# Sampling kernel: own strip stored by phases, signs as a seventh plane, smaller loads for each pair

### What does this kernel compute?

```python
def reference(x, ...):                # x: (32, 16, 64, 64) float32
    x = _L0_conv_ref(x, ...)          # patch and window attention
    x = _L1_conv_ref(x, ...)          # the part that the change touches
    x = _L2_conv_ref(x, ...)          # conv, relu, conv, plus input
    return _L3_conv_ref(x, ...)       # the same again

def _L1_conv_ref(x, W_ref, b_ref, W_ws, b_ws):
    off = conv3x3(x, W_ref) + b_ref   # 4 fields of (y, x) offsets per channel and pixel
    offs = concat([off, 0, 2.0 - off])           # 9 places: field, centre, mirrored field
    samp = _grid_sample_zeros(x, base + offs)    # bilinear
    scr = samp.transpose(3, 4, 0, 1, 2).reshape(B, H, W, C, 9)
    return einsum('bhwck,ck->bhwc', scr, W_ws).transpose(0, 3, 1, 2) + b_ws + x
```

### What does the change do?

Four edits. `own` keeps its lines by phase, so that each of the four stores of the strip writes one contiguous run per image; the residual loads and the image loads, which want lines in order, become 6 instead of 1 per unit and 8 instead of 2 per pair. The signs become plane 6 of `planes` and leave with the same store as the other planes, where 4 more stores wrote them in line order; the pair's sign load puts them in order in 32 loads of 2 KB where 8 loads of 8 KB did. The offset stage's input lines come in halves, each with its own semaphore. The counts of the semaphore waits follow.

```diff
             def load(g):
                 s, b = g % IN_SLOTS, g * IMAGES

-                since(sp, conv_done, (g - IN_SLOTS + 1) * UNITS)
-                sp.dma_start(x_in[s][0:PHASES * CH].rearrange("p b g w -> p b (g w)"),
-                             attended[b:b + IMAGES, :, :, 0:16, :].rearrange("b r c g w -> (r c) b (g w)")
-                             ).then_inc(x_loaded[s], 16)
-                sp.dma_start(x_in[s][PHASES * CH:K].rearrange("p b g w -> p b (g w)"),
-                             attended[b:b + IMAGES, 0:BAND_ROWS - PHASES, :, 1:17, :].rearrange("b r c g w -> (r c) b (g w)")
-                             ).then_inc(x_loaded[s], 16)
+                for u in range(UNITS):
+                    lines, below = (slice(u * ROWS_OF_UNIT + d, (u + 1) * ROWS_OF_UNIT + d) for d in (0, 1))
+
+                    since(sp, conv_done, (g - IN_SLOTS) * UNITS + u + 1)
+                    sp.dma_start(x_in[s][0:PHASES * CH, :, lines, :].rearrange("p b g w -> p b (g w)"),
+                                 attended[b:b + IMAGES, :, :, lines, :].rearrange("b r c g w -> (r c) b (g w)")
+                                 ).then_inc(x_loaded[s][u], 16)
+                    sp.dma_start(x_in[s][PHASES * CH:K, :, lines, :].rearrange("p b g w -> p b (g w)"),
+                                 attended[b:b + IMAGES, 0:BAND_ROWS - PHASES, :, below, :].rearrange("b r c g w -> (r c) b (g w)")
+                                 ).then_inc(x_loaded[s][u], 16)

             for axis in range(2):
                 sp.dma_start(band[axis][:], w_ref[axis]).then_inc(consts, 16)
...
                 if g == OWN_AT:
                     sp.wait_ge(strips_loaded, PHASES * 16)
                     for r in range(PHASES):
-                        sp.dma_start(own[:, r:PHASE_ROWS * PHASES:PHASES, :],
-                                     strip[r][:].rearrange("p (g w) -> p g w", w=PAD)).then_inc(own_stored, 16)
+                        sp.dma_start(own[:, r].rearrange("i g w -> i (g w)"), strip[r][:]).then_inc(own_stored, 16)
                 if g == FIRST_AT:

                     sp.wait_ge(own_stored, PHASES * 16)
                     sp.wait_ge(stored[0], STORES)
-                    for to, src in ready.of_pair(0, own, planes, sides):
+                    for to, src in ready.of_pair(0, own, planes):
                         sp.dma_start(to, src).then_inc(ready_loaded, 16)
                         loads += 1
             sp.wait_ge(ready_loaded, loads * 16)
...
             for n in range(TOTAL):
                 g, u, r = n // UNITS, n % UNITS, n % RING
                 s = g % IN_SLOTS
-                if u == 0:
-                    pe.wait_ge(x_loaded[s], (g // IN_SLOTS + 1) * 32)
+                pe.wait_ge(x_loaded[s][u], (g // IN_SLOTS + 1) * 32)

                 since(pe, dist_done, n - RING + 1)
                 for axis in range(2):
...
             def store(g):
                 s, b = g % SLOTS, g * IMAGES
                 act.wait_ge(part3_done, (g + 1) * UNITS)
-                act.dma_start(planes[:, b:b + IMAGES].rearrange("v b f (r x) -> (b f r) v x", r=PHASES), out[s][:, 0:SIDES, :]
+                act.dma_start(planes[:, b:b + IMAGES].rearrange("v b f (r x) -> (b f r) v x", r=PHASES), out[s][:]
                                ).then_inc(stored[s], 16)
-                for r in range(PHASES):
-                    act.dma_start(sides[b:b + IMAGES].rearrange("b f (g r w) -> r (b f) g w", r=PHASES, w=SIDE)[r],
-                                   out[s][r:FULL:PHASES, SIDES, :].rearrange("p (g w) -> p g w", w=SIDE)
-                                   ).then_inc(stored[s], 16)

             for n in range(TOTAL + 1):
                 if n < TOTAL:
...

     in_channel = BATCH // PAIR
     return slice(q % in_channel * PAIR, (q % in_channel + 1) * PAIR), q // in_channel
+
+
+def residual_rows(own, first, u, to):
+
+    loads = []
+    for t in range(UNIT):
+        row = 1 + (u * UNIT + t) * 2
+        at = to[t * CH:(t + 1) * CH]
+        if row % PHASES == PHASES - 1:
+            loads += [(at[:, 0, :], own[first:first + CH, PHASES - 1, row // PHASES, :]),
+                      (at[:, 1, :], own[first:first + CH, 0, row // PHASES + 1, :])]
+        else:
+            loads.append((at, own[first:first + CH, row % PHASES:row % PHASES + 2, row // PHASES, :]))
+    return loads
+
+
+RESIDUALS = UNIT + UNIT // 2
+SIDE_PLANE = 2 * PARTS


 def weighed_early():
...

     def image_of(self, q, own):

-        return [(self.image[q % 2][i * SIDE:(i + 1) * SIDE, :], own[q * PAIR + i, 1:1 + SIDE, 1:1 + SIDE]) for i in range(PAIR)]
+        first = [1 if r == 0 else 0 for r in range(PHASES)]
+        return [(self.image[q % 2][i * SIDE + (r - 1) % PHASES:(i + 1) * SIDE:PHASES, :],
+                 own[q * PAIR + i, r, first[r]:first[r] + SIDE // PHASES, 1:1 + SIDE])
+                for i in range(PAIR) for r in range(PHASES)]

     def coords_of(self, q, m, planes):

...
                  planes[first + part, b, c * FIELD:(c + 1) * FIELD, 0:SIDE])
                 for row, first in ((0, PARTS), (XROW, 0)) for part in range(PARTS)]

-    def side_of(self, q, sides):
+    def side_of(self, q, planes):

         b, c = images(q)
-        fields = sides[b, c * FIELD:(c + 1) * FIELD, :].rearrange(
-            "b m (k h s e x) -> b s e m k h x", h=2, s=2, e=2, x=COLS // 2)
-        return [(self.side[r * QUARTER + 8 * s:r * QUARTER + 8 * s + 8, :].rearrange("p (h x) -> p h x", h=2), fields[r // 2, s, r % 2])
-                for r in range(GROUP) for s in range(2)]
-
-    def of_pair(self, q, own, planes, sides):
+        fields = planes[SIDE_PLANE, b, c * FIELD:(c + 1) * FIELD, :].rearrange(
+            "b m (r k h s e w) -> b s e h k m r w", r=PHASES, h=2, s=2, e=2, w=SIDE)
+        return [(self.side[r * QUARTER + 8 * s + k:r * QUARTER + 8 * s + 8:2, h * COLS // 2:(h + 1) * COLS // 2]
+                 .rearrange("p (r w) -> p r w", w=SIDE), fields[r // 2, s, r % 2, h, k])
+                for r in range(GROUP) for s in range(2) for h in range(2) for k in range(2)]
+
+    def of_pair(self, q, own, planes):
         coords = [load for m in range(FIELD) for load in self.coords_of(q, m, planes)]
-        return [*coords, *self.edges_of(q, planes), *self.image_of(q, own), *self.side_of(q, sides)]
+        return [*coords, *self.edges_of(q, planes), *self.image_of(q, own), *self.side_of(q, planes)]

     def loads(self, ins):
         for_rows = [(t[row + DATA:row + ROWS_, :], ins["base_rows"][axis])
...

             def load_unit(u, s):
                 sp.dma_start(taken[s][:], flat[bass.ds(u, 1)].rearrange("u p t k -> (u p) t k")).then_inc(taken_loaded[s], 16)
-                sp.dma_start(x_in[s][:].rearrange("p r w -> p (r w)"),
-                             own[OWN_IMAGES + u // UNITS * CH:OWN_IMAGES + (u // UNITS + 1) * CH,
-                                 1 + u % UNITS * UNIT_ROWS:1 + (u % UNITS + 1) * UNIT_ROWS, :]
-                             .rearrange("c (t r) w -> t c (r w)", r=TWO)).then_inc(x_loaded[s], 16)
+                for to, src in residual_rows(own, OWN_IMAGES + u // UNITS * CH, u % UNITS, x_in[s]):
+                    sp.dma_start(to, src).then_inc(x_loaded[s], 16)

             def body(q, slot, before, after, unit):
                 if unit is not None:
...
-    planes = dram("planes", (2 * PARTS, BATCH, FIELDS, PIX), BF16)
-    sides = dram("sides", (BATCH, FIELDS, PIX), BF16)
+    planes = dram("planes", (SIDE_PLANE + 1, BATCH, FIELDS, PIX), BF16)
     samples = dram("samples", (OWN_CH, PLACES, BATCH, PIX))
-    own = dram("own", (OWN_IMAGES + OWN_ROWS, PHASE_ROWS * PHASES, PAD))
+    own = dram("own", (OWN_IMAGES + OWN_ROWS, PHASES, PHASE_ROWS, PAD))
```

More of the change, by code:

```diff
@@ L1142, with offset_planes @@
 BAND_ROWS = PHASES + TAPS - 1
-def offset_planes(nc, attended, w_ref, b_ref, first_row, own_rows, own, planes, sides, ready, ins):
+def offset_planes(nc, attended, w_ref, b_ref, first_row, own_rows, own, planes, ready, ins):
     with ExitStack() as ctx:
@@ L1164, in offset_planes @@
         SLOTS, IN_SLOTS = 3, 2
-        STORES = 16 * (1 + PHASES)
+        STORES = 16
         CONSTS = 16 * 4
@@ L1186, in offset_planes @@
         cleared, ready_loaded = sem("cleared"), sem("ready_loaded")
-        x_loaded = [sem(f"x_loaded{s}") for s in range(IN_SLOTS)]
+        x_loaded = [[sem(f"x_loaded{s}{u}") for u in range(UNITS)] for s in range(IN_SLOTS)]
         conv_done, side_done, first_done, dist_done = sem("conv_done"), sem("side_done"), sem("first_done"), sem("dist_done")
@@ L1466, with sample_and_weigh @@
 PICK_SCALE = -1.0 / ONE
-def sample_and_weigh(nc, own, planes, sides, samples, ready):
+def sample_and_weigh(nc, own, planes, samples, ready):
     with ExitStack() as ctx:
@@ L1652, in body @@
                         store(q - 1)
-                        load(ready.side_of(q, sides), side_loaded)
+                        load(ready.side_of(q, planes), side_loaded)
                     if after:
```

(19 more changed lines are left out.)

### What did one profiled run look like?

One profiled execution on the slowest core, in us unless ns is written; L12 is line 12 of the kernel. 1 busy time (PEld: TensorE's weight loads), 2 busy tenths in 40 slices (PEclk: granted clock), 3 DMA queues, 4 the chain that ended last, 5 costly groups with the idle time before them and its releaser, 6 DMA issues. The chain is left out here.

```text
span 2808.7 us, 52402 instructions; the slowest of 8 cores (2784.4 to 2808.7 us)
## 1 busy us (share of the span) xinstructions
PE 2531.6 (90%) x20244; PEld 1276.2 (45%) x20244; DVE 1503.6 (54%) x2527; ACT 1336.6 (48%) x1721; POOL 922.4 (33%) x1280
## 2 busy tenths in 40 slices
PE   1889889999999979999856199999999999999969
PEld 0334358888888746666511033333333333333322
DVE  7154316767666632222133366676666777777742
ACT  2144322222221110000012199999999999999920
POOL 1111111111111000000032266666666666666631
PEclk9999999999999989999978599999999999999989
DMA  7889851012111579889289800101000111111121
GB/s 209 267 283 310 288 172 38 30 44 68 35 36 34 166 201 231 238 229 244 83 197 169 135 18 26 26 25 27 26 26 25 34 35 35 40 36 36 32 62 44
DMA packets 183407, 299.11 MB, mean 106 GB/s; under 512 B 52420, under 2 KB 142680, under 8 KB 168280
## 3 DMA queue, kind: packets, MB, share of 16 engines
q1 hardware_dynamic: 133208, 242.10, 30.4%
q10 hardware_dynamic: 41216, 23.55, 4.7%
q0 software_dynamic: 8736, 30.11, 3.8%
HBM read 247.97 MB, written 45.63 MB: 105 GB/s over the span
## 5 line engine op out<-in xcount | busy, mean ns | idle before, releaser
L1791 ACT ACTIVATE smp_away<-smp_t 128x1024 int32<-128x1024 f32 (+1 forms) x1056 | 1008.1, 1012 | 63.2 <-PE smp_t L1700 44.1
L1802 DVE SCALAR_TENSOR_TENSOR smp_picked<-smp_away,smp_line 128x512 f32<-128x512 int32 x1024 | 658.0, 684 | 320.4 <-PE smp_line L1734 314.2
L1901 POOL TENSOR_SCALAR smp_near<-smp_away 128x512 f32<-128x512 int32 (+1 forms) x1056 | 673.3, 640 | 390.2 <-ACT smp_away L1791 370.2
L1734 PE MATMUL smp_line<-smp_near,ready_image 64*64 64x512 f32 (+1 forms) x4352 | 545.8, 576 | 1.6 <-DVE smp_picked L1802 0.5
L1696 PE MATMUL smp_t<-ready_coords,ready_spread 64*64 64x512 bf16 x2048 | 406.1, 390 | 59.3 <-PEq L37 57.5
L1700 PE MATMUL smp_t<-ready_coords,ready_spread 64*64 64x512 bf16 x2048 | 401.9, 390 | 0.0
L1755 PE MATMUL smp_value_ps<-smp_picked,ready_fold 128*32 128x256 f32 x4096 | 327.2, 391 | 0.8 <-DVE smp_picked L1802 0.8
L651 PE MATMUL att_proj<-feats_coarse,att_w_coarse 128*128 128x512 f32 x768 | 306.1, 399 | 8.3 <-POOL att_w_fine L876 8.3
L653 PE MATMUL att_proj<-feats_fine,att_w_coarse 128*128 128x512 f32 x768 | 300.2, 391 | 0.0
L652 PE MATMUL att_proj<-feats_coarse,att_w_fine 128*128 128x512 f32 x768 | 299.9, 390 | 0.0
L1696 PEld LDWEIGHTS smp_t<-ready_coords,ready_spread 64*64 64x64 bf16 x2048 | 112.8, 105 | 397.8 <-issue 203.9
(11 more groups left out here) (205 smaller groups left out, 2405.9 us busy)
## 6 DMA issues: line engine op xcount, KB each, us to landing
fr_slots<-in_Wv_w_dram SPq DMA_DIRECT2D x64, 1024.0 KB, 7.2
late_rows<-in_Wout_w_dram SPq DMA_DIRECT2D x32, 2048.0 KB, 14.6
planes<-off_out ACTq DMA_DIRECT2D x8, 1536.0 KB, 21.3
ready_coords<-planes SPq DMA_DIRECT2D x256, 48.0 KB
attended<-exp_lines ACTq DMA_DIRECT2D x32, 264.0 KB, 21.8
off_x_in<-attended SPq DMA_DIRECT2D x8, 1056.0 KB
w_ring<-in_pool_pixels_dram SPq DMA_DIRECT2D x16, 512.0 KB, 5.3
fr_x<-in_tokens_dram POOLq DMA_DIRECT2D x16, 512.0 KB, 10.0
```

The lines of the kernel that those rows point to most:

```text
L1734: last = pe.matmul(line[half * SIDE:(half + 1) * SIDE, 0:n], image[slot][i * SIDE:(i + 1) * SIDE, :], rhs, start=True, stop=True)
L1791: act.activation(away[step % AWAY_RING][:, :, 0:n], t_ps[s][:, :, 0:n], ACT.Abs, scale=ONE).then_inc(away_done, 1)
L1802: dve.scalar_tensor_tensor(to, by, ONE, line, ALU.subtract, ALU.mult).then_inc(picked_done, 1)
L1901: pool.tensor_scalar(near[w % X_RING][:, 0:n], away[step % AWAY_RING][:, 0, 0:n], -1.0 / ONE, 1.0, ALU.mult, ALU.add).then_inc(weight_done, 1)
```

### What were the times without the change?

| what | value |
|---|---|
| median of 3 runs | 2836.66 us (2836.22 to 3005.76) |
| profiled execution, its time | 2810.47 us |
| its span on the slowest core | 2808.7 us (cores 2784.4 to 2808.7) |
| PE busy | 2531.6 us (90%) |
| VectorE, ScalarE, GpSimd busy | 1503.6, 1336.6, 922.4 us (54%, 48%, 33%) |
| PE idle from the last offset matmul's group to the first sampling matmul | 57.50 us |
| PE busy from 1640 to 2600 us of the span (sampling) | 959.00 of 960 us |
| DMA moved in the span | 299.11 MB, mean 106 GB/s |

### What was predicted before the run?

Transfers were to pace the offset stage, and SyncE's issues beyond its free time to lengthen sampling: 2836 - 50 + 105 + 5, about 2896 us. Strongest alternative near 2805; faster 0.09, within 2% 0.41, slower 0.50.

### Did it help?

New time over old: 1.156, so slower.

The changed kernel takes 3291.55 us (3286.13 to 3413.72) against 2844.42 beside it, 1.156 times the kernel before (95% interval 1.149 to 1.163): slower.

The account below looks back on a forecast made before the run.

Parts of the forecast that it names:

- The offset stage gives back 35 to 65 us, say 50: Offset stage: longer store pieces return part of ScalarE's 71.8 us wait; earlier TensorE start from half loads is included.
- SyncE has 5.4 us free in an early pair and 4.1 in a late one: Sampling stage: early pairs need 6.5 to 8.4 us more SyncE issue time, late ones 8.1 to 11.2; the excess lengthens them.
- the 14 early and 15 late pairs of the sum: Sampling stage: excess of 1 to 3 us over 14 pairs and 4 to 7 over 15, 75 to 150 us.
- A sign load costs what an edge load costs, 0.33 us: Sampling stage, SyncE: 32 sign loads at 0.33 us take 10.5 us against 5.48 for 8, so 5.0 more per pair.
- that case, over 300 us: Sampling stage: a reordering load costs as much as an old sign load, 0.69 us, losing over 300 us; held unlikely.
- Images cost 1.5 to 3.4 us more: Sampling stage, SyncE: image loads go from 2 issues in 1.15 us to 8 at 0.33 to 0.57 each, per pair.
- Residual loads 1.6 to 2.8 us more: Sampling stage, SyncE: late pairs issue five more residual loads, adding 1.6 to 2.8 us each pair.
- Some 10 us hidden by buffered loads: Sampling stage: buffered loads hide some 10 us of the 75 to 150 us excess, leaving about 105.
- 5 us more in the last stage: Final stage: its extra residual issues cost perhaps 5 us.

### Why the direction was right and the size wrong

The main cause: SyncE's one queue issues every transfer of the sampling stage, and the 32 sign loads hold it 20.5 us for each pair where 8 held it 5.5. The queue went from about 28 us in a 33.6 us pair (33.6 less the 5.4 that it had free) to 47.9 us early and 50.9 us late, and the pair now lasts as long as the queue issues. With the signs alone put back as a tensor of their own with 8 loads, everything else as changed, the kernel took 2836.88 us, 0.9% more than the kernel before beside it, where the whole change took 15.6% more: some 420 us hang on the sign part. The stages say the same: on core 5 sampling took 1074 us before, 1549 with the change and 1113 with the signs put back.

- *The offset stage gives back 35 to 65 us, say 50, mostly from ScalarE's wait of 71.8 us behind its own sign stores.* The size was right: 197 to 149 us on the slowest cores, 48 less. The reason was right only in part. Over all cores the stage took 191 us on average before, 165 with the old sign stores put back and 147 with the change, so about 27 us came from the strip and the half loads together, which no run separates, and 18 from storing the signs with the planes. The 71.8 us were also only the part of that wait from 1500 us on; over the whole stage it was 107.7 us, and with the sign stores put back 76.6 (on core 5), for 18 us of stage.
- *SyncE has 5.4 us free in an early pair and 4.1 in a late one, and what goes beyond that lengthens the pair.* Right. The wait among the coordinate loads shrank from 8.32 to 2.98 us and the excess showed: 47.9 - 33.6 = 14.3 us early, 50.9 - 33.7 = 17.2 late, over the 14 early and 15 late pairs of the sum some 460 us; the stage grew by 475.
- *A sign load costs what an edge load costs, 0.33 us.* This step failed. It cost 0.64 from start to start (20.5 / 32), 0.60 of it in the issue, so the signs took 15.0 us more for each pair and not 5.0. An edge load itself took 0.40 us on the slowest core of the changed kernel (2.40 / 6), still far below. The nearer row was the old sign load itself, which also picks a reordered pattern out of DRAM: 5.48 / 8 = 0.69 us. The prediction named that case, over 300 us, and held it unlikely. The edge load was taken as the price of any small load, yet a sign load of a quarter of the bytes was still issued in 0.556 us, and one to half the partitions in 0.592.
- *Images cost 1.5 to 3.4 us more.* A little over: 4.87 - 1.15 = 3.7 us, 0.61 for each load. *Residual loads 1.6 to 2.8 us more*: right, 2.80 - 0.59 = 2.2 us. These two alone lengthened the sampling stage by 39 us in the run with the signs put back: its early pairs, where the images' 3.7 us are below the 5.4 free, took no longer than before (32.9 and 33.7 us), and its late ones took about 37.
- *Some 10 us hidden by buffered loads*: no run shows this term, which is too small to matter against 475. *5 us more in the last stage* was too low: 12 to 17, by core.

The transfers themselves are not it. DMA was busy for 0.08 of the sampling stage, and with 8 of the 32 loads issued from ScalarE's queue, the same bytes in the same pieces, the kernel fell to 3120.52 us: on core 4 the pair took 42.65 us instead of 47.0, 4.4 less, for 8 x 0.64 = 5.1 us taken off SyncE. The Trainium skill (DMA: Bandwidth & Descriptors, Issuing engines are not separate DMA queues) says that issuing from several engines saves only the issuing sequencer's time, and that this is usually small beside the transfer. The first half agrees with this run, which gave back most of the time taken off SyncE. The second does not hold here: summed over the 32 loads of a pair that time, 20.5 us, is most of what made the queue the bottleneck, and the measurement decides.

Nor is it TensorE's clock, though the granted clock of the sampling stage fell from 1.00, the 2.4 GHz level, to a mean of 0.87, and TensorE's busy time for nearly the same matmuls grew from 1071.61 to 1169.43 us. TensorE still idled 380 of 1550 us, and with the signs put back the clock was 0.99 again. In an early pair of the changed kernel (from 2019 us on) it was 0.76 for 13 us after an idle stretch of 9.58 us, and then 1.00 for 25 us. The lower clock goes with the waiting.

The number of loads is not all of it either. Cutting the old kernel's 8 sign loads into 32 plain ones, 2 KB each as in the change, cost its sampling stage 34 us on an even core and 172 on an odd one, because such a load was issued in 0.30 or 0.42 us. The change's loads at 0.60 make the rest. What makes them dear stays open: a quarter of the bytes and pieces, adjacent partitions instead of every second one, and half the partitions were tried, and none moved the price by a tenth.

### What carries over to other kernels?

Where one queue issues everything in a loop, add up its issues for one turn and compare the sum with the turn before splitting a transfer: here a wait among the loads was the whole budget, and beyond it the issues were paid nearly in full. Size does not give the price of a new load: loads of 2 KB cost 0.30, 0.42 or 0.60 us to issue here. So let the dearest plausible row, here that of the load replaced, set the far end of the range. Storing contiguously was a gain of its own here; the reordering that it pushed into the loop over pairs cost some 24 times as much (435 us of sampling on core 5, for 18 us of the offset stage).

### What did the runs show of the hardware?

The same issue costs differently on odd and even cores. The edge loads of the kernel before on core 2, then on core 3, in the view of the tile that they fill (ns, min/median/max):

```profile
L1604 SPq DMA_DIRECT2D ready_edge_coords<-planes x186: 224/259/837, 1612.7 to 2628.2; - x186
```

```profile
L1604 SPq DMA_DIRECT2D ready_edge_coords<-planes x186: 225/337/901, 1594.3 to 2610.4; - x186
```

The median is 0.26 us on cores 0, 2, 4 and 6 and 0.34 on 1, 3, 5 and 7, in the kernel before, the changed one and every other run where it was read. The dear sign loads show no such difference (0.60 on all eight). With 32 plain sign loads in the kernel before it decided the time: 0.30 against 0.42 us for an issue, 1109 against 1246 us of sampling on cores 0 and 1. A price read on one core is thus not yet the price on the slowest.
